# Values in seven block products, receptance in eight, and another order of layer 1's operands in the tile loop

**Profile.** One profiled execution on the slowest core, in us unless ns is written; L12 is line 12 of the kernel. 1 busy time (PEld: TensorE's weight loads), 2 busy tenths in 40 slices (PEclk: granted clock), 3 DMA queues, 4 the chain that ended last, 5 costly groups with the idle time before them and its releaser, 6 DMA issues.

```text
span 1530.0 us, 28756 instructions
## 1 busy us (share of the span) xinstructions
PE 1472.9 (96%) x10404; PEld 1356.6 (89%) x10404; DVE 1191.2 (78%) x1712; ACT 1006.0 (66%) x1581; POOL 103.1 (7%) x133
## 2 busy tenths in 40 slices
PE   8999999999999999999999999999999999999998
PEld 7988898998979989898898989989899897998998
DVE  6786888778788786977868788687877878878665
ACT  7885674766657576575855757657476665757655
POOL 1113000010100101001010010100001010010100
PEclk9999999999999999999999999999999999999999
DMA  9977574655737457375574646647465573655653
GB/s 356 387 272 241 167 244 116 234 147 186 243 118 242 143 178 242 121 240 150 183 215 141 234 132 210 188 164 236 121 223 161 192 240 108 242 144 185 190 182 124
DMA packets 105374, 300.02 MB, mean 196 GB/s; under 512 B 10496, under 2 KB 41856, under 8 KB 103552
## 3 DMA queue, kind: packets, MB, share of 16 engines
q1 hardware_dynamic: 97184, 291.75, 55.8%
q0 software_dynamic: 8160, 7.87, 4.1%
HBM read 265.44 MB, written 33.09 MB: 195 GB/s over the span
## 4 chain that ended last, share of the span: by engine, by line
PE 75%; DVE 11%; issue 7%; ACT 5%; DMA 1%; DVEq 0%; ACTq 0%; POOL 0%; SPq 0%; POOLq 0%
PE acc L755 20%; PE acc L757 20%; PE acc L729 5%; PE acc L730 5%; PE att L626 4%; PE acc L781 4%; PE acc L783 4%; PE att L687 3%; DVE blocks L1802 3%; PE acc L884 2%; PE acc L886 2%; DVE blocks L1793 1%; DVE mix_v L1612 1%; ACT blocks L1217 1%; ACT L1217 1%
## 5 line engine op out<-in xcount | busy, mean ns | idle before, releaser
L755 PE MATMUL acc<-op_hi,ring 128*128 128x256 f32 x3360 | 820.2, 287 | 35.9 <-ACT acc L1208 27.2
L757 PE MATMUL acc<-op_lo,ring 128*128 128x256 f32 x3360 | 795.7, 280 | 0.0
L755 PEld LDWEIGHTS acc<-op_hi,ring 128*128 128x128 f32 x3360 | 634.1, 189 | 56.5 <-issue 52.5
L757 PEld LDWEIGHTS acc<-op_lo,ring 128*128 128x128 f32 x3360 | 635.8, 189 | 3.9
L1807 DVE TENSOR_TENSOR op_lo<-blocks,op_hi 128x1024 fp32r<-128x1024 f32 (+2 forms) x271 | 340.3, 1267 | 55.1 <-ACT op_hi L1177 48.7
L1177 ACT ACTIVATE op_hi<-blocks 128x1024 fp32r<-128x1024 f32 (+2 forms) x263 | 284.4, 1093 | 133.9 <-DVE blocks L1802 90.5
L729 PE MATMUL acc<-x_hi,w_rnd 128*128 128x512 f32 x420 | 168.1, 400 | 2.4 <-DVE blocks L1793 2.3
L730 PE MATMUL acc<-x_lo,w_rnd 128*128 128x512 f32 x420 | 166.6, 397 | 0.0
L1217 ACT ACTIVATE blocks<-parts,vec 128x256 f32<-128x256 f32 x240 | 101.1, 498 | 64.1 <-DVE parts L1865 61.5
L1217 ACT ACTIVATE blocks<-acc,vec 128x256 f32<-128x256 f32 x268 | 104.5, 473 | 46.0 <-PE acc L757 38.7
L781 PE MATMUL acc<-w_rnd,op_hi 128*128 128x256 f32 x504 | 122.0, 284 | 0.0
(11 more groups left out here) (247 smaller groups left out, 2004.6 us busy)
## 6 DMA issues: line engine op xcount, KB each, us to landing
ring<-scratch SPq DMA_DIRECT2D x426, 512.0 KB, 4.1
scratch<-stage SPq DMA_DIRECT2D x11, 1024.0 KB, 11.9
stage<-in_w_ffn SPq DMA_DIRECT2D x10, 1024.0 KB, 10.2
x_in<-in_x SPq DMA_DIRECT2D x32, 256.0 KB, 4.6
out<-x_next SPq DMA_DIRECT2D x30, 256.0 KB, 4.6
out<-mix_v POOLq DMA_DIRECT2D x30, 256.0 KB, 4.3
mix_r<-in_x_T SPq DMA_DIRECT2D x14, 512.0 KB, 5.8
norm<-norm_rows SPq DMA_DIRECT2D x14, 512.0 KB, 4.3
```

Of the source, the lines that this page charges most:

```text
L755: pe.matmul(out, act(w), act(op_hi[:, k, c, :]), start=(begins and c == 0 and m % 2 == 0), stop=False, skip_group_check=True)
L757: mm = pe.matmul(out, act(w), act(op_lo[:, k, c, :]), start=False, stop=(c == QC - 1), skip_group_check=True)
```

**Starting point.**

- time, median of 3 runs: 1530.75 us (1530.71 to 1532.75)
- the profiled execution's own time: 1531.68 us
- its span: 1530.0 us
- TensorE matmul (PE) busy: 1472.9 us, 96%
- VectorE (DVE) busy: 1191.2 us, 78%
- ScalarE (ACT) busy: 1006.0 us, 66%
- chain that ended last, by engine: PE 75%, DVE 11%, issue 7%, ACT 5%
- PE idle before line 755, all of it: 35.9 us, of which 27.2 us until ACT's line 1208

**Task.**

```python
xk, xv, xr = (h * m + h_prev * (1 - m) for m in (mix_k, mix_v, mix_r))   # h = layernorm(x)
k = xk @ W_k.T; v = xv @ W_v.T; r = sigmoid(xr @ W_r.T)                  # 256 x 256 each
x = x + (r * wkv_scan(k, v, decay, first)) @ W_o.T
h = layernorm(x)
h = silu(h @ w1.T * s1) * (h @ w2.T * s2)                                # 256 -> 1024
h = gelu(h @ h1.T * sh1)                                                 # layer 1, 1024 x 1024
h = gelu(h @ h2.T * sh2)                                                 # layer 2, 1024 x 1024
x = x + (h @ w3.T) * s3                                                  # 1024 -> 256
```

**Modification.** The receptance goes back to `project` in eight block products (chunks 4 and 5), so the second call of `quad_inputs`, `quad_sums`, `again` and `copy_quads` goes. Layer 1 takes its operands in the order that the last tile had already, and so has no order of its own for the last tile. ScalarE's and VectorE's lists are changed around it.

```diff
-        OPERANDS = [(B11, T1, B21, T2, B22, T3, T4), (B11, T1, T2, B22, T3, B21, T4)]
+        OPERANDS = [(B11, T1, T2, B21, T3, B22, T4), (B11, T1, T2, B22, T3, B21, T4)]
-        WEIGHTS = [(A11, S1, A12, S2, S4, S3, A22), (A11, S1, S2, S4, S3, A12, A22)]
+        WEIGHTS = [(A11, S1, S2, A12, S3, S4, A22), (A11, S1, S2, S4, S3, A12, A22)]
...
                     step(i, 0, 5)
-                    project_part(i + 1, 1, 0)
-                    step(i, 0, 6, [0])
-                    project_part(i + 1, 1, 1)
-                    step(i, 0, 6, [1])
-                    project_part(i + 1, 1, 2)
+                    project(WHOLE, i + 1, [4])
+                    step(i, 0, 6)
                     step(i, 1, 0, [0])
-                    project_part(i + 1, 1, 3)
+                    project(WHOLE, i + 1, [5])
                     step(i, 1, 0, [1])
...
                 hi23(i, 0)
+                p1(i, 0)
                 hi23(i, 1)
                 hi45(i, 1)
                 copy_kvr(WHOLE, i + 1, [0])
-                p1(i, 0)
                 copy_kvr(WHOLE, i + 1, [1])
+                p5(i, 0)
                 again(i + 1, 0, 0)
+                again(i + 1, 0, 1)
+                u2(i, 0)
+                hi6(i)
                 g11(i, 0)
-                again(i + 1, 0, 1)
                 hiB11(i)
-                p5(i, 0)
-                hi6(i)
-                u2(i, 0)
                 copy_quads(i + 1, 0)
                 exp_new(WHOLE, i + 1)
                 exp_old(WHOLE, i + 1)
                 share(WHOLE, i + 1)
-                again(i + 1, 1, 0)
+                g22(i, 0)
                 g12(i, 0)
-                g22(i, 0)
-                again(i + 1, 1, 1)
+                copy_kvr(WHOLE, i + 1, [4])
                 hiB22(i)
                 hiT1(i)
                 g21(i, 0)
-                copy_quads(i + 1, 1)
+                copy_kvr(WHOLE, i + 1, [5])
...
                 mix_difference(WHOLE, t)
+                prod(i, 7)
                 mix(WHOLE, t, 0)
                 mix(WHOLE, t, 1)
-                prod(i, 7)
-                lo23(i, 0)
-                lo23(i, 1)
-                quad_inputs(t, 0)
                 t23(i, 1)
                 lo45(i, 0)
                 lo45(i, 1)
+                quad_inputs(t, 0)
+                lo23(i, 0)
+                lo23(i, 1)
                 mix(WHOLE, t, 2)
...
                 lo6(i)
-                quad_inputs(t, 1)
                 loB11(i)
+                c22(i, 0)
+                gain(WHOLE, t)
                 c12(i, 0)
-                gain(WHOLE, t)
-                c22(i, 0)
                 t1b(i)
                 recurrence(WHOLE, t, 0)
                 t23b(i)
-                quad_sums(t, 1)
                 loT1(i)
```

More of the change, by code:

```diff
@@ L146, in build @@
     X_AFTER = 19
-    DVE_EXTRA = 0
+    DVE_EXTRA = 2
     BLOCK = 32
@@ L240, in build @@
         B11, T1, B21, B22, T2, T3, T4, B12 = range(8)
-        OPERANDS = [(B11, T1, B21, T2, B22, T3, T4), (B11, T1, T2, B22, T3, B21, T4)]
+        OPERANDS = [(B11, T1, T2, B21, T3, B22, T4), (B11, T1, T2, B22, T3, B21, T4)]
         A11, S1, A12, S2, S4, S3, A22, A21 = range(STEPS + 1)
-        WEIGHTS = [(A11, S1, A12, S2, S4, S3, A22), (A11, S1, S2, S4, S3, A12, A22)]
-        LAST_OPERANDS = [(B11, T1, T2, B21, T3, B22, T4), OPERANDS[1]]
-        LAST_WEIGHTS = [(A11, S1, S2, A12, S3, S4, A22), WEIGHTS[1]]
+        WEIGHTS = [(A11, S1, S2, A12, S3, S4, A22), (A11, S1, S2, S4, S3, A12, A22)]
         C12, C22 = 0, 1
-        def operands(t):
-            return LAST_OPERANDS if isinstance(t, int) and t == NT - 1 else OPERANDS
         PLAIN_STEPS = 2 * 2 * 4
@@ L358, in build @@
         WHOLE = Mixing(ctx, nc, DC, range(n_seq), HALVES, SEG, [BANK[b] for b in (6, 7, 6, 7)], by_block(norm[:]),
-                       Chain(ctx, nc, "dve_chain", 42), Chain(ctx, nc, "pool_chain", 2), ahead=1, seqs_ahead=0, like=FIRST[0])
+                       Chain(ctx, nc, "dve_chain", 40), Chain(ctx, nc, "pool_chain", 2), ahead=1, seqs_ahead=0, like=FIRST[0])
         pe_a, pe_b, pe_half, pe_w3 = (tally(n, k) for n, k in (("pe_a", HC), ("pe_b", HC), ("pe_half", HALF_STEPS), ("pe_w3", 2)))
@@ L384, in build @@
         dve_rows = tally("dve_rows", 1, 1, ahead=-2)
-        dve_quad, act_again, pe_part = (tally(n, k, 1, ahead=-2) for n, k in (("dve_quad", 4), ("act_again", 4), ("pe_part", 4)))
+        dve_quad, act_again, pe_part = (tally(n, k, 1, ahead=-2) for n, k in (("dve_quad", 2), ("act_again", 2), ("pe_part", 2)))
         mix_sums = ctx.enter_context(nc.semaphore("mix_sums"))
@@ L450, in fill, with load_ring @@
                 ld_ring[n % SLOTS].add(sp.dma_start(ring[:, n % SLOTS, :, :].rearrange("p c o -> p (c o)").bitcast(F32), src))
-            def load_ring(n, weights=WEIGHTS):
+            def load_ring(n):
                 l, s, h = n // (2 * STEPS), n // 2 % STEPS, n % 2
-                fill(n, scratch[l, weights[l][s], h])
+                fill(n, scratch[l, WEIGHTS[l][s], h])
             def load_plain(l, n):
@@ L473, in load_plain, with refill @@
                     sp.dma_start(flat(eighth[l]), src).then_inc(ld_eighth[l], 16)
-            def refill(i, last=False, following=WEIGHTS, more_x=False):
+            def refill(i, last=False, more_x=False):
                 for n in range(HALF_STEPS - SLOTS if last else HALF_STEPS):
                     sp.wait_ge(pe_half.sem, pe_half.at(i, n + 1))
-                    load_ring((n + SLOTS) % HALF_STEPS, LAST_WEIGHTS if last else following if n + SLOTS >= HALF_STEPS else WEIGHTS)
+                    load_ring((n + SLOTS) % HALF_STEPS)
                     if more_x and n == X_AFTER:
@@ L576, in _ @@
             sp.sem_inc(ld_x.sem, 16 * n_seq)
-            refill(NT - 2, following=LAST_WEIGHTS)
+            refill(NT - 2)
             stored(NT - 2)
@@ L616, in project @@
                     if s is WHOLE and j >= 2:
-                        pe.wait_ge(s.act_kvr.sem, s.act_kvr.at(t, j - 1))
+                        pe.wait_ge(s.act_kvr.sem, s.act_kvr.at(t, max(4, j - 1) if j >= 4 else j - 1))
                     elif j >= 4:
@@ L733, in step @@
                 def step(i, l, s, halves=(0, 1)):
-                    k = operands(i)[l][s]
+                    k = OPERANDS[l][s]
                     begins = k in (B11, T1)
@@ L1132, in receptance @@
                 act.wait_ge(s.act_kvr.sem, s.act_kvr.at(t))
-                if not isinstance(t, int):
-                    act.wait_ge(dve_quad.sem, dve_quad.at(t, 4))
                 s.act_exp.add(act.activation(r_sb[:, :, s.cols], r_sb[:, :, s.cols], ACT.Tanh, scale=0.5))
@@ L1196, in part @@
             def part(i, l, k, src, dst, done):
-                act.wait_ge(pe_half.sem, pe_half.at(i, 2 * STEPS * l + 2 * (operands(i)[l].index(k) + 1)))
+                act.wait_ge(pe_half.sem, pe_half.at(i, 2 * STEPS * l + 2 * (OPERANDS[l].index(k) + 1)))
                 done.add(act.activation(parts[:, dst, :, :], src[:].rearrange("p (m t) -> p m t", m=QC), ACT.Copy))
@@ L1229, in g11 @@
             def g11(i, l):
-                act.wait_ge(pe_half.sem, pe_half.at(i, 2 * STEPS * l + 2 * (operands(i)[l].index(B21) + 1)))
+                act.wait_ge(pe_half.sem, pe_half.at(i, 2 * STEPS * l + 2 * (OPERANDS[l].index(B21) + 1)))
                 for c in range(QC):
@@ L1252, in hiB22 @@
                 act.wait_ge(act_g22.sem, act_g22.at(i, QC))
-                if isinstance(i, int):
-                    act.wait_ge(pe_half.sem, pe_half.at(i, 2 * (LAST_OPERANDS[0].index(B22) + 1)))
+                act.wait_ge(pe_half.sem, pe_half.at(i, 2 * (OPERANDS[0].index(B22) + 1)))
                 hi(B22, ALL, act_hiB22)
@@ L1859, in after @@
             def after(i, l, k):
-                dve.wait_ge(pe_half.sem, pe_half.at(i, 2 * STEPS * l + 2 * (operands(i)[l].index(k) + 1)))
+                dve.wait_ge(pe_half.sem, pe_half.at(i, 2 * STEPS * l + 2 * (OPERANDS[l].index(k) + 1)))
             def c12(i, l):
```

**Outcome.** Faster: a run takes 2.7% less time than it did.

The changed kernel takes 1490.54 us (median; 1489.03 to 1493.94), the kernel before 1531.75 us in the runs beside it: a ratio of 0.9733, 95% interval 0.9714 to 0.9753. The span of the profiled execution fell from 1530.0 to 1488.8 us.

What follows compares the result with a forecast made beforehand. The prediction took TensorE, busy 96% of the span, as the bound: 3.25 + 0.6 - 1 = 2.85 us a tile, times 14 tiles, is 40 us, so 1491 us, range 1479 to 1508 us.

Steps and rivals of the forecast that it cites:

- 3.25 us of waits: TensorE's waits in a loop pass, 2.05 us for `p1`, 0.6 us for `quad_sums`, 0.6 us for `c22`: all go.
- 0.6 us of TensorE work: Receptance on TensorE: two wide chunks cost 3.6 us a tile, seven products' narrow instructions about 4.2 us; 0.6 us gained.
- 1 us of new waits: Layer 2's T2: TensorE comes about 4 us earlier, the low parts' chain only about 3 us; about 1 us lost.
- this wait and its reason: Layer 1's third step waits 2.05 us for `p1`, which ScalarE's list puts behind a rounding that sat idle 3.95 us.
- the wait for the sums goes with the sums: Receptance: the two `quad_sums` waits vanish with their operation; 0.6 us a pass.
- B22 now stands between T3 and T4, so `c22` has a step to hide in: Layer 1: T4 waited 0.6 us for `c22` right behind T3; with B22 between them that wait goes.
- some 2 us of small work each: VectorE and ScalarE each lose some 2 us of small work a tile, but they limit the gain.
- The strongest way to slower: Waits move to layer 2's T1 and T2, 3.5 us a tile; receptance 0.5 us dearer; about 1540 us; slower 0.04.

**Why the prediction came out right, and which of its steps were wrong.**

The time was forecast at 1491 us and measured at 1490.54, but that it came so near is in part luck. The sum was 3.25 us of waits plus 0.6 us of TensorE work less 1 us of new waits, 2.85 us in each of 14 passes, 40 us. A pass got only 2.1 us shorter; 8 us of clock, which the sum didn't have, and some 6 us ahead of and behind the 13 passes measured from start to start made up for it.

**Main cause.** The largest part is the copy p1, the copy of layer 1's first product from accumulator X to Y, which ScalarE made too late in each pass. With that one line moved in the kernel before, and nothing else, the time fell from 1529.61 to 1501.91 us. The wait of 2.06 us went, and with it the fall of the granted clock that followed it in five of 13 passes (94.5 us instead of 92.9); a new wait of 0.72 us took some of it back. Moving the copy back in the changed kernel cost 26 us. The forecast had this wait and its reason right.

**The second part: the receptance in eight block products.** On top of the early copy it brought 1501.91 down to 1480.22 us. Not because TensorE has less to do: its waits of 0.61 us for VectorE's sums of the receptance (`quad_sums`) and of 0.59 us for `c22`, the sum on VectorE that the product T4 waits for, went. The forecast was right that the wait for the sums goes with the sums (it speaks of two; the trace has one a pass).

**The gain of 0.6 us in TensorE's own work was wrong: it lost 0.2 to 0.4 us.** The forecast multiplied the 14 narrow matmul records of the seven products by the busy time of their group and got 4.2 us, against 3.6 us for the wide ones of the eight. But records of neighbouring matmuls overlap. TensorE's timeline of the changed kernel shows it for two narrow products, that of the kernel with the early copy, the receptance in eight and the old order for a wide chunk, which is four block products:

```profile
802.30 0.59 PE L618 MATMUL att<-mix_v,wm 128*128 128x256 f32 x2
802.73 0.59 PE L618 MATMUL att<-r_sb,w_sums 128*128 128x256 f32 x2
802.97 0.47 PE L747 MATMUL acc<-op_hi,ring 128*128 128x256 f32 x1
803.28 0.28 PE L749 MATMUL acc<-op_lo,ring 128*128 128x256 f32 x1
```

```profile
723.16 1.88 PE L620 MATMUL att<-mix_r,wm 128*128 128x512 f32 x4
724.77 0.39 PE L754 MATMUL acc<-op_hi,ring 128*128 128x256 f32 x1
725.00 0.28 PE L756 MATMUL acc<-op_lo,ring 128*128 128x256 f32 x1
```

A narrow product is two records that together last 0.59 us, but the next product starts 0.43 us later. The records of layer 1 follow each other every 0.117 us; with one such step taken off for the L747 and the L754 record, the two products cost 803.28 - 802.30 - 0.12 = 0.86 us and the wide chunk 725.00 - 723.16 - 0.12 = 1.72 us. Both are 0.43 us for a block product, so the seven cost 3.0 us and the eight 3.4 us: one more block product costs what a block product costs. The Trainium skill, "TensorE: Matmul & The Clock Gate", sections "Single matmul latency" and "Back-to-back issue gap", gives (398 + N)/2.4 ns for the latency of a single bf16 matmul at the full clock and N/2.4 + 2.5 ns for the isolated gap between two; an estimate from it for N = 256 is 272 and 109 ns. The records of L747 and L749, whose operands are rounded float32 and not bf16, come near: 0.28 us long, some 117 ns from start to start.

The lengths of the passes agree. Less the waits listed, a pass was 92.9 - 3.26 = 89.6 us before and 90.8 - 1.09 = 89.7 us after; putting the seven products back alone left 92.25 - 2.95 = 89.3 us. But a wait costs more than the list shows, as it is counted only from the end of the last record, and the first record behind it runs longer too (0.35 instead of 0.28 us, and 0.19 instead of 0.12 us to the next start). The wait of 0.23 us shows it: the last record ahead of it starts at 829.19 and the second one behind it at 829.89, 0.70 us for two steps that otherwise take 0.23 us. So some 0.2 us come on top of each wait, by an estimate from these rows. With that, a pass less its waits is 0.2 to 0.4 us longer with eight products than with seven in each of the three pairs of kernels that allow it: 89.3 us in the changed kernel against 89.0 before and 88.9 with the seven put back, and with the early copy and the old order 89.2 against 89.0 us.

**"B22 now stands between T3 and T4, so `c22` has a step to hide in" was right but not needed, and the new order costs time.** With the early copy and the receptance in eight, but the old order and lists, the wait for `c22` was already gone, as a chunk of the receptance stands between T3 and T4 there, and the kernel took 1480.22 us. The new order with its lists made it 1490.54 us. It removes a wait of 0.72 us for the copies of the keys and brings 1.09 us in layer 2. B22 ends a step later, so the lists put `g22`, the four gelus that need T3, ahead of `g12`, the four that need B22; and the difference of T1, which waits for `g12`, starts 1.6 us later (3.41 instead of 1.82 us after the first gelu). With the receptance in seven put back into the new lists, the wait for its sums, which come behind that difference, was longer by the same 1.6 us. That the 10 us between the two orders come from this, and not from another line of the lists, is read from the traces; the swap of `g12` and `g22` alone was not tried.

**"A new wait of about 1 us" in layer 2 was right**: 0.23 us before T1 and 0.86 before T2. The forecast had TensorE come about 4 us earlier there, and the chain of ScalarE and VectorE that makes the low parts only about 3 us. Counted from the start of the pass (VectorE's scaled x), the low parts of T2 were there after 56.6 us before and after 54.4 us in the changed kernel, 2.2 us earlier; TensorE began T2 after 56.9 us before, and after 54.5 - 1.09 = 53.4 us if its two new waits are taken off, 3.4 us earlier. Both were taken too large, and their difference was right. But VectorE need not have been late. Counted from TensorE's first product for the values, the low parts of T1 are there after 829.59 - 802.30 = 27.3 us in the changed kernel, and after 732.51 - 706.99 = 25.5 us in the one with the old order, which has no such wait:

```profile
706.99 0.67 PE L625 MATMUL att<-mix_v,wm 128*128 128x256 f32 x2 [0.72 <-ACT k_sb L1093]
```

```profile
731.29 1.22 DVE L1799 TENSOR_TENSOR op_lo<-blocks,op_hi 128x1024 fp32r<-128x1024 f32 x1
```

Of these 1.8 us VectorE's delay is one half (it is done 49.6 instead of 48.7 us after the start of the pass); the other half is that TensorE, which doesn't wait for the keys, begins the values 0.9 us earlier (22.3 instead of 23.2 us).

**Smaller slips.** VectorE and ScalarE were to lose some 2 us of small work each in a pass. VectorE's busy time fell by 29.5 us over the span, 2.1 us a pass, but ScalarE's by 0.7 us in all: the two copies of whole chunks take about what the small copies took. The strongest way to slower had the exponentials "now ahead of both gelus"; they stood ahead of `g12` and `g22` in the old list too, and what moved is the order of these two. Its waits in layer 2 came, at 1.09 us instead of 3.5 us.

**Missed: the clock.** 94.5 - 92.9 = 1.6 us in five of 13 passes, 8 us, from a wait that was priced at its length alone. The granted clock behind that wait shows it in the kernel before already: 0.88 over 14 us in such a pass.

**What to carry to other kernels.**

Where one engine is over 95% busy, look for what stands in an in-order list ahead of the operation that it waits for: here one copy moved by three places gave 28 of 41 us. Price a wait of TensorE by the length of the passes with it, as the clock may fall behind it, and price its work from start to start of matmuls, not by the length of their records. Try the parts of a combined change apart: one of the three here cost some 10 us and was hidden by the gain of the other two.

**What was not expected of the hardware.**

The granted clock falls behind a single wait of some 2 us in work that is otherwise dense, and not each time. In these runs it fell behind waits of 1.70 us in none of 14, of 2.06 us in 5 of 13, of 2.21 us in 3 of 14 and of 2.61 us in 10 of 14; so the length of the wait alone doesn't settle it. Each such fall cost 1.5 to 1.7 us. With waits of 3.51 us all but the first pass took 95.4 us or more, and a stretch of 17 us behind one of them had a granted clock of 0.82.

Cut finer, the trace shows the level itself. In the kernel before, TensorE stood 2.06 us until 821.84 us; then the granted clock is 0.95 from 822 to 823 us, 0.50 in each of the three stretches of 1 us from 823 to 826, 0.84 in the next and 1.00 from 827 on, with TensorE busy all the while. 0.50 is 1.2 GHz. The Trainium skill, "TensorE: Matmul & The Clock Gate", section "What's actually happening", gives the gate two states, 2.4 and 1.2 GHz. The trace agrees: the 0.88 over 14 us is a mean of stretches at 1.00 and at 0.50.
